# A two-block attention and expert kernel: the order of its steps remade, work moved between engines, and products of zeros added on TensorE

### What is the reference?

```python
x = x + xattn0(layernorm(x), ctx_1024)        # 16 heads of 8, softmax over 77, with biases
x = x + moe0(layernorm(x))                    # 8 experts: sum over the top 2 of w * (relu(x @ w1)**2 @ w2)
x = x + xattn1(ctx_1024, layernorm(x))        # softmax over 77, + decoded, then a layernorm with gamma and beta
x = x + block(layernorm(x))
# xattn1: nan scores -> -inf, nan attention -> 0, nan values -> 0
# block(src):
q = rope(src @ Wq); k = rope(src @ Wk_c @ Wk); v = src @ Wv_c @ Wv     # 16 heads of 8, 512 keys
y = rmsnorm(src + softmax(q @ k.T / sqrt(8)) @ v @ Wo) * norm1_w
shared = swiglu(y @ W_shared_in) @ W_shared_out
routed = sum_e(w_e * (swiglu(y @ W1_shared) @ W2_experts[e]))          # gated, top 2 of one group of 4
out = rmsnorm(y + shared + routed) * norm2_w
```

### What does the change do?

The list of steps is remade, with the fills for the first scores ahead of the load of `f0y` (the experts' second weights), and sequence 1's first attention ahead of sequence 0's experts. The places that borrow a `pairs_ps` buffer change with it. The layernorms' scaling goes from ScalarE to VectorE, as a subtraction and a multiplication, which leaves out GpSimd's product of mean and factor. All squares of the experts are ScalarE's; before, VectorE had half. The sum and splitting of the rotated queries and keys (`SUM_ON_POOL`) go from VectorE to GpSimd, with the casts on ScalarE. Every second guard (a maximum with zero on the probabilities of layer 1) goes from GpSimd to VectorE. Constants are set by memsets alone, those of `Vc` and `mcat` on VectorE. TensorE gets `products`: matmuls of the zeros by the constant `ones` with 512 columns, whose results are never read. They stand at the start (8 of them), and ahead of the steps listed: for an entry of MISC_PLACES they go to `misc_ps`, after the reading of its last contents; for one of OWN_PLACES to the buffer that the step itself then overwrites. The last number of an entry says how many.

```diff
-    LOAD f0, FILL c0, LOAD f0y, STAT n0 0, FILL q1, FILL q0, STAT n0 1, CKV 0, NORM n0 0, XT n0 0, NORM n0 1, QS 0 0,
...
+    LOAD f0, LOAD rows, FILL q0, FILL c0, LOAD wb, FILL q1, FILL k0, STAT n0 0, NORM n0 0, STAT n0 1, CKV 0,
+    NORM n0 1, XT n0 0, QS 0 0, XT n0 1, QS 0 1, SMAX 0 0 0 0, SMAX 0 0 1 0, SMAX 0 0 2 0, SMAX 0 0 3 0, SMAX 0 0 4 0,
+    SMAX 0 0 5 0, SMAX 0 0 6 0, SMAX 0 0 7 0, MCH 0 0 0, SMAX 0 1 0 0, MTR 0 0 0, SMAX 0 1 1 0, LOAD f0y,
+    SMAX 0 1 2 0, SMAX 0 1 3 0, SMAX 0 1 4 0, SMAX 0 1 5 0, ST 0 0 0 0, ST 0 0 1 0, SMAX 0 1 6 0, ST 0 0 2 0,
+    ST 0 0 3 0, SMAX 0 1 7 0, PV 0 0 0 0, OC 0 0 0, ST 0 0 4 0, ST 0 0 5 0, MCH 0 1 0, MTR 0 1 0, OTR 0 0 0,
...
-ACT_SQUARES = {("FH", b, e) for b in range(B) for e in range(1, E, 2)}
+ACT_SQUARES = {("FH", b, e) for b in range(B) for e in range(E)}
 ACT_MAX_ROWS = set()
 
-SUM_ON_POOL = False
+SUM_ON_POOL = True
+
+DVE_GUARDS = {("ST", 1, b, p, 0) for b in range(B) for p in range(1, HP, 2)}
+
+
+
+MISC_PLACES = """
+    SMAX 0 1 6 0 1, ST 0 0 3 0 1, PV 0 0 3 0 2, ST 1 0 2 0 6, PV 1 0 0 0 3, ST 1 1 0 0 1, SMAX 2 0 1 0 2,
+    SMAX 2 0 1 1 2, SMAX 2 0 1 3 1, ST 1 1 1 0 2, ST 1 1 2 0 2, SMAX 2 0 2 0 2, ST 1 1 4 0 2, SMAX 2 0 2 3 2,
+    SMAX 2 0 3 2 5, SMAX 2 0 3 3 2, ST 1 1 6 0 2, MTR 2 0 0 2, PV 1 1 2 0 3, ST 2 0 0 2 2, SMAX 2 0 4 0 2,
+    ST 2 0 1 2 2, SMAX 2 0 5 0 1, ST 2 0 2 2 2, SMAX 2 0 7 1 2, SMAX 2 0 7 2 2, SMAX 2 0 7 3 3, OTR 2 0 0 2,
+    SMAX 2 1 1 0 1, SMAX 2 1 1 2 1, SMAX 2 1 1 3 1, ST 2 0 5 2 1, ST 2 0 5 3 1, ST 2 1 1 1 1
+"""
+OWN_PLACES = """
+    CKV 0 18, QS 0 0 3, XT n0 1 5, QS 0 1 3, SMAX 0 0 0 0 10, MTR 0 0 0 5, MTR 0 1 0 1, OTR 0 0 3 1, XT n2 0 5,
+    QS 1 0 3, MTR 1 0 0 2, XT n2 1 22, XT n4 0 2, SMAX 1 1 0 0 8, MTR 1 1 0 7, SMAX 2 0 0 0 8, MTR 2 0 0 2,
+    ST 2 0 0 0 3, XT n4 1 1, ST 2 0 4 0 1, OP 2 1 3
+"""
+FIRST_PRODUCTS = 8
...
             def STAT(step, kind, b):
                 pool.wait_ge(*after("NORMSTATS", kind, b))
-                power = tt(rstd[b][:, :], var[b][:, :], minus_half, ALU.pow)
-                if kind[0] == "n":
-                    link(power)
-                    power = tt(shift[b][:, :], nmean[b][:, :], rstd[b][:, :], ALU.mult)
-                power.then_inc(done["RSTD"], 1)
+                tt(rstd[b][:, :], var[b][:, :], minus_half, ALU.pow).then_inc(done["RSTD"], 1)
...
             def ST(step, layer, b, p, kt):
-                if layer != 1:
+                if layer != 1 or step in DVE_GUARDS:
                     return
                 n = prob_turn[layer, b, p // 2, kt]
                 pool.wait_ge(*pairs.read(step))
                 heads = pT[n % PT_BUFS][0:C, 2 * (p % 2):2 * (p % 2) + 2, :]
-                pool.tensor_scalar(heads, heads, 0.0, None, ALU.max).then_inc(done["GUARD"], 1)
+                pool.tensor_scalar(heads, heads, 0.0, None, ALU.max).then_inc(done["GUARDP"], 1)
...
             pool.memset(zeros[:, :].bitcast(U32), 0)
-            link(pool.memset(ones[:, :], 1.0))
-            pool.wait_ge(loaded["consts"], 16)
-            pool.tensor_scalar(ones[:, :], ones[:, :], col["three"], None, ALU.mult).then_inc(planes_set, 1)
-            for l in range(2):
-                for b in range(B):
-                    last = pool.memset(Vc[l][b][0:C, :, :], 0.0)
-            link(last)
-            for l in range(2):
-                for b in range(B):
-                    last = pool.memset(Vc[l][b][0:C, :, DH:DH + 1], 1.0)
-            last.then_inc(zeroed, 1)
-            for i in range(2):
-                last = pool.memset(mcat[i][:, :].bitcast(U32), 0)
+            link(pool.memset(ones[:, :].bitcast(U32), 0))
+            link(pool.memset(ones[0:3 * DH, :], 1.0))
+            pool.memset(ones[64:64 + 3 * DH, :], 1.0).then_inc(planes_set, 1)
+            pool.wait_ge(planes_set, 1)
+            for b in range(B):
+                pool.memset(V[b][:, :, :, DH + 1:VW], 0.0)
+                last = pool.memset(V[b][:, :, :, DH:DH + 1], 1.0)
             last.then_inc(zeroed, 1)
             for step in schedule:
                 if step[0] in parts:
                     parts[step[0]](step, *step[1:])
-                if step == ("NORM", "n0", 1):
-                    for b in range(B):
-                        last = pool.memset(V[b][:, :, :, :], 0.0)
-                    link(last)
-                    for b in range(B):
-                        last = pool.memset(V[b][:, :, :, DH:DH + 1], 1.0)
-                    last.then_inc(zeroed, 1)
...
+            small_steps = [s for s in schedule if "misc" in psum_uses(s)]
+
+            def products(to, n):
+                for _ in range(n):
+                    mm(to, zeros[:, 0:P], ones[:, :])
+
+            def keep_awake(step):
+                if step in MISC_PRODUCTS:
+                    before = [s for s in small_steps if schedule.index(s) < schedule.index(step)]
+                    if before:
+                        pe.wait_ge(*misc.read(before[-1]))
+                    products(misc_ps[:, :], MISC_PRODUCTS[step])
+                if step in OWN_PRODUCTS:
+                    unit = psum_uses(step)[0]
+                    wait_free(pairs if unit == "pairs" else misc, step)
+                    products(pair_ps(step)[:, 0, :] if unit == "pairs" else misc_ps[:, :], OWN_PRODUCTS[step])
...
+            pe.wait_ge(planes_set, 1)
+            products(misc_ps[:, :], FIRST_PRODUCTS)
             pe.wait_ge(loaded["consts"], 16)
             pe.wait_ge(consts_cast, 1)
             for step in schedule:
                 if step[0] in parts:
+                    keep_awake(step)
                     parts[step[0]](step, *step[1:])
...
-            def NORM(step, kind, b):
-                if kind[0] != "n":
-                    return
-                src, dst = NORMS[kind]
-                act.wait_ge(*after("RSTD", kind, b))
-                for t in range(T):
-                    ins = nc.scalar.activation(dst[b][:, t, :], src[b][:, t, :], ACT.Identity,
-                                               bias=shift[b][:, t:t + 1], scale=rstd[b][:, t:t + 1])
-                ins.then_inc(done["NORM"], 1)
...
             def NORM(step, kind, b):
-                if kind[0] == "n":
-                    return
                 src, dst = NORMS[kind]
                 dve.wait_ge(*after("RSTD", kind, b))
+                if kind[0] == "n":
+                    for t in range(T):
+                        ins = V_.tensor_scalar(dst[b][:, t, :], src[b][:, t, :], mv[b][:, t, 0:1], rstd[b][:, t:t + 1],
+                                               ALU.subtract, ALU.mult)
+                    ins.then_inc(done["NORM"], 1)
+                    return
                 for t in range(T):
                     ins = V_.scalar_tensor_tensor(out=dst[b][:, t, :], in0=src[b][:, t, :], scalar=rstd[b][:, t:t + 1],
...
+            def ST(step, layer, b, p, kt):
+                if step not in DVE_GUARDS:
+                    return
+                n = prob_turn[layer, b, p // 2, kt]
+                dve.wait_ge(*pairs.read(step))
+                heads = pT[n % PT_BUFS][0:C, 2 * (p % 2):2 * (p % 2) + 2, :]
+                V_.tensor_scalar(heads, heads, 0.0, None, ALU.max).then_inc(done["GUARDD"], 1)
 
...
+            for layer in range(2):
+                for b in range(B):
+                    V_.memset(Vc[layer][b][0:C, :, DH + 1:VW], 0.0)
+                    V_.memset(Vc[layer][b][0:C, :, DH:DH + 1], 1.0)
+            for i in range(2):
+                last = V_.memset(mcat[i][:, :].bitcast(U32), 0)
+            last.then_inc(blanked, 1)
```

More of the change, by code:

```diff
@@ L47 @@
 ROWS0 = 2
-COLS = ("bq0", "bk0", "bq1", "bk1", "three")
+COLS = ("bq0", "bk0", "bq1", "bk1")
 ORDER = """
-    LOAD f0, FILL c0, LOAD f0y, STAT n0 0, FILL q1, FILL q0, STAT n0 1, CKV 0, NORM n0 0, XT n0 0, NORM n0 1, QS 0 0,
[L54 to L97, removed]
@@ new lines @@
+    PV 0 0 1 0, OC 0 0 1, ST 0 0 6 0, ST 0 0 7 0, OTR 0 0 1, PV 0 0 2 0, OC 0 0 2, FILL c1, ST 0 1 0 0, ST 0 1 1 0,
+    PV 0 0 3 0, OC 0 0 3, ST 0 1 2 0, ST 0 1 3 0, OTR 0 0 2, OTR 0 0 3, PV 0 1 0 0, XT z0 0, OC 0 1 0, ST 0 1 4 0,
+    ST 0 1 5 0, OP 0 0, STAT n1 0, PV 0 1 1 0, OC 0 1 1, ST 0 1 6 0, ST 0 1 7 0, OTR 0 1 0, OTR 0 1 1, PV 0 1 2 0,
+    OC 0 1 2, NORM n1 0, CKV 1, XT n1 0, PV 0 1 3 0, OC 0 1 3, OTR 0 1 2, FH 0 0, FH 0 1, RT 0, RTE 0, OTR 0 1 3,
+    FH 0 2, FH 0 3, FY 0 0, XT z0 1, FY 0 1, FH 0 4, OP 0 1, FH 0 5, FH 0 6, STAT n1 1, NORM n1 1, FH 0 7, XT n1 1,
@@ new lines @@
+    FY 0 2, FY 0 3, STAT n2 0, NORM n2 0, FH 1 0, RT 1, FH 1 1, XT n2 0, QS 1 0, RTE 1, FH 1 2, FY 1 0, FH 1 3, ZQ 0,
+    SMAX 1 0 0 0, SMAX 1 0 1 0, SMAX 1 0 2 0, SMAX 1 0 3 0, SMAX 1 0 4 0, FILL k1, SMAX 1 0 5 0, SMAX 1 0 6 0,
+    SMAX 1 0 7 0, ZQ 1, FH 1 4, MCH 1 0 0, MTR 1 0 0, FY 1 1, ST 1 0 0 0, ST 1 0 1 0, ST 1 0 2 0, ST 1 0 3 0,
+    ST 1 0 4 0, PV 1 0 0 0, OC 1 0 0, OTR 1 0 0, ST 1 0 5 0, FH 1 5, PV 1 0 1 0, OC 1 0 1, ST 1 0 6 0, ST 1 0 7 0,
```

(44 more changed lines are left out.)

23 lines of the change are left out of this document (11 added, 12 removed).

### Where does the old version spend its time?

How to read it: one execution, slowest core, us unless ns; L and a number is a source line. 1 busy time by engine, 2 the same in 40 slices (tenths; PEclk the granted TensorE clock), 3 DMA queues, 4 the chain that set the end, 5 groups by cost and what they waited for, 6 DMA issues and landing times.

```text
span 378.2 us, 4711 instructions
## 1 busy us (share of the span) xinstructions
PE 290.9 (77%) x1678; PEld 130.5 (35%) x1678; DVE 262.2 (69%) x653; ACT 163.8 (43%) x210; POOL 77.0 (20%) x67
## 2 busy tenths in 40 slices
...
DMA packets 13447, 16.33 MB, mean 43 GB/s; under 512 B 3568, under 2 KB 12016, under 8 KB 13040
## 3 DMA queue, kind: packets, MB, share of 16 engines
...
HBM read 6.46 MB, written 0.52 MB: 18 GB/s over the span
## 4 chain that ended last, share of the span: by engine, by line
PE 48%; DVE 24%; issue 8%; ACT 8%; DMA 6%; SPq 3%; POOL 2%; POOLq 0%; DVEq 0%; ACTq 0%
PE pairs_ps L553 33%; DVE mx L1027 12%; PE out_ps L553 10%; ACT pT L837 4%; DMA qT<-qpl 3%; DVE mx L1031 3%; SPq L426 3%; PE misc_ps L553 2%; PE misc_ps L567 2%; DMA qT<-mpl 2%; DVE turned L918 1%; ACT XN L791 1%; DVE rest L918 1%; ACT oT L857 1%; PE misc_ps L704 1%
## 5 line engine op out<-in xcount | busy, mean ns | idle before, releaser
L837 ACT ACTIVATE pT<-pairs_ps 128x1024 f32<-128x1024 f32 (+1 forms) x96 | 94.1, 1025 | 71.3 <-PE pairs_ps L553 70.9
L1027 DVE TENSOR_REDUCE mx<-pairs_ps 128x2 f32<-128x1024 f32 x64 | 74.3, 1217 | 4.4 <-PE pairs_ps L553 3.9
L471 POOL TENSOR_TENSOR rstd<-var,consts 128x4 f32<-128x4 f32 x14 | 14.2, 1017 | 239.5 <-DVE var L939 133.9
L553 PE MATMUL pairs_ps<-experts,hid 128*128 128x128 f32 (+1 forms) x352 | 61.9, 334 | 0.0
L503 POOL TENSOR_SCALAR pT<-pT 77x1024 f32<-77x1024 f32 x16 | 44.0, 2764 | 46.3 <-ACT pT L837 46.3
L553 PEld LDWEIGHTS pairs_ps<-experts,hid 128*128 128x128 f32 x352 | 44.9, 192 | 16.2 <-issue 16.2
L553 PE MATMUL pairs_ps<-XT,experts 128*128 128x512 f32 x96 | 45.7, 620 | 0.3 <-ACT XT L783 0.2
L553 PE MATMUL out_ps<-pT,V 128*32 128x512 f32 x256 | 37.0, 667 | 0.1
L553 PE MATMUL pairs_ps<-kT,qT 64*128 64x512 bf16 x128 | 27.8, 466 | 9.0 <-DVE mx L1027 3.6
L1031 DVE TENSOR_REDUCE mx<-pairs_ps 128x8 f32<-128x616 f32 x32 | 23.4, 794 | 13.2 <-PE pairs_ps L553 13.2
L553 PE MATMUL pairs_ps<-qT,kT 64*128 64x512 bf16 x128 | 24.5, 409 | 6.3 <-DVE mx L1027 3.9
...
## 6 DMA issues: line engine op xcount, KB each, us to landing
...
```

The costliest lines, as they stand in the source:

```text
L471: return pool.tensor_tensor(out, a, c, op)
L553: return nc.tensor.matmul(out, lhsT, rhs, start=start, stop=stop)
L837: nc.scalar.activation(pT[n % PT_BUFS][0:rows_, 2 * (p % 2):2 * (p % 2) + 2, :], pair_ps(step)[0:rows_, :, :], ACT.Exp, scale=SCALE[layer] ...
L1027: V_.tensor_reduce(mx[k][:, t, :, p % n], ps[:, :, :], AX.X, ALU.max).then_inc(pairs.read_sem(step), 1)
```

### What were the times without the change?

| quantity | value |
|---|---|
| profiled execution, whole | 379.97 us |
| its span | 378.2 us |
| TensorE matmul busy | 290.9 us (77%), 1678 matmuls |
| VectorE busy | 262.2 us (69%) |
| ScalarE busy | 163.8 us (43%) |
| GpSimd busy | 77.0 us (20%) |
| mean granted TensorE clock | 0.881 |
| chain that ended last | PE 48%, DVE 24%, issue 8%, ACT 8%, DMA 6% |

### Did it help?

Change in run time: -2.6%.

The changed kernel takes 369.65 us in the median of 11 runs (366.95 to 372.52), the kernel before 378.5 us beside it. The ratio is 0.9742, with a 95% interval of 0.9702 to 0.9781: 8.9 us faster, where 18 were forecast. All ratios here leave out runs more than 1.5% above a kernel's fastest; for kernels whose times scatter the median of all runs is given too.

What follows compares the result with a forecast made beforehand. The kernel was taken as bound in turn by TensorE waiting for loads and stacked planes, by half clock, and by VectorE. Sum: 378.9 - 4 - 7 + 3 - 5 - 2 - 4 + 1 = 361 us, range 349 to 373.

Steps and rivals of the forecast that it cites:

- The start: First score products waiting for the stacked queries' copy: a later one-megabyte expert-weight load and earlier fills take off 4 us.
- The clock: TensorE at 160-180 and 200-220 us: full instead of half clock takes off about 4 us and 3 us.
- products that run over: Zero products stand mostly in waits that exist anyway; 3 us is allowed for those that run over.
- VectorE relieved: Rotations and squares leave VectorE, norm pieces and guards come back: net about 8.6 us, 5 of them where VectorE bounds.
- Guards: GpSimd needs 2764 ns a guard; halving its share removes waits in the second attention, about 2 us.
- norms: Norms without ScalarE's 484 ns pieces shorten four chains by about 1 us each: 4 us.
- The order: The remade order of steps: no size given, only "plus or minus what the remade order does" after the sum.
- The stated way to a slower kernel: Longer rotation route and obstructing zero products cost 3 us at each of eight waits, 385 us; slower by over 2%: 0.06.

### Why was the prediction right in direction and too high in size?

**The outcome and its main cause.** The change made the kernel 8.9 us faster (378.5 to 369.65 us, ratio 0.9742). The cause that the runs isolate is the zero products within the remade order: without them the changed kernel took 378.5 us in the median of ten runs, against 378.7 us for the kernel before. By the medians the remade order and the moved work together brought nothing, and the products the whole 8.8 us. The split is less sure than that: the ten runs scattered from 370.4 to 384.9 us, and by the two fastest alone (370.4 and 374.4) the products would be worth about 3 us and the order with the moved work 6. The products' results are never read, and what the traces show of their effect is TensorE's clock: the granted clock was 1.00 against 0.72 without them between 120 and 140 us, and 1.00 against 0.50 between 200 and 220. That the clock is the whole of it isn't shown. They don't bring it by themselves either: the 141 later products put into the kernel before made it slower, 387.5 us.

**The forecast** was 361 us with a range of 349 to 373. The time lies in the range; the gain was half of the 18 us summed. That it came so near is in part luck: 9 of these us, at the start and on VectorE, didn't come, two moved parts turned out to be needed far beyond their price, and the order wasn't in the sum.

**The start (forecast -4 us): wrong sign.** The step said that the fills sent earlier and the late one-megabyte load would free the DMA engines for the stacked queries. The first scores began at 27.24 us instead of 25.7. The queries' last plane was ready sooner, 16.84 us instead of 20.23, but its stacking took longer: the scores began 10.4 us behind the plane instead of 5.5, and the median copy landed after 6.5 us instead of 4.3. The load that stands "later" in the list is an issue by ScalarE, which had nothing to do in between, so it went out at 17.06 us, in the midst of the copies, while the smaller one (640 KB) that went out there before had moved to the front. That the copies lost their time to it was not tried by itself. Nor do the 47 early products explain it: in three kernels without them the first scores began at 24.45, 24.71 and 27.23 us. With these 47 left out and all others kept the kernel took 367.1 us, which can't be told from 369.65.

**The clock (forecast -7, and +3 for products that run over): the mechanism borne out as far as the traces go, the size too small.** It netted -4 in the sum and 8.8 us in the medians. The step read the time at half clock rightly and took off only what VectorE would leave. In the remade order the stretch from the first maxima of the last attention to the end shrank from 189.0 us without products to 184.0 with them, and 6.6 us more had been gained ahead of it. Both numbers are from one execution each, and the one without products was among the slowest of its ten. Some 4 us of its loss only differ from execution to execution: another kernel with the same instructions up to 149 us got through its first attention 4.4 us faster, and in it the value products, eight at a time, went over from 1.94 to 1.06 us some 8 us earlier. Part of the step's reasoning on VectorE stands too. In the kernel before with later products the clock rose from 0.50 to 0.97 between 200 and 220 us, VectorE was busy for 19.4 of the 20 us, and from the first maxima of the last attention to the end it was still 186 us. Which products earn the gain is open: with only the 47 around the start of the last attention the median was 372.0 us, but the clock between 200 and 220 us was 0.55.

**VectorE relieved (forecast -5 us): wrong, nothing.** With the rotations put back on it VectorE was busy 10.7 us longer and the kernel took 368.3 us, no more than the changed one. The step counted busy time saved on the engine that bounds, and left out that the two rotations before the last attention are themselves what the attention waits for: 8.9 us on VectorE, 12.9 us over GpSimd and ScalarE.

**Guards (forecast -2 us) and norms (forecast -4 us): far too small, as parts of this order.** With all guards on GpSimd again the changed kernel took 380.9 us, 11 more; with the norms on ScalarE again 386.2 us, 17 more. The forecast priced a norm by its own length: 484 ns a piece. What it costs is what stands behind it: ScalarE stood 10.64 us at one norm whose statistics weren't there, and the next expert's relu began 5.2 us after its own products were done. The guards' eight in a row kept GpSimd for 21.9 us where it had 12.3.

This is one engine's queue at work: nothing passes an instruction that waits. The Trainium skill says the same in "PSUM — Partial Sum Buffer", section "Engine vs sequencer instructions": "ScalarE/VectorE/GpSimdE queues are strict FIFO". The trace agrees: the relu's input was there for 5.2 us, and it didn't pass the norm.

**The order (forecast "plus or minus"): the missing term.** The sum gave the moved work 10 us net of its own and the order none. In the order of before, with no products, the moved work took 400.0 us, 21 us more than the kernel before. In the remade order, with products but without the moved work, the kernel took 408.3 us, 39 us more than the changed one. So each half of the change alone is a heavy loss, and the remade order mostly pays for the moved work: 21.5 us (400.0 to 378.5), which ends at the starting time. Terms priced one by one from rows of the kernel before, where each operation stands in another place of its queue, can't be summed to this.

**The stated way to a slower kernel** (rotations' longer route and products in the way) was priced too high: the longer route is there, 4 us for the first pair of rotations, but the relief of VectorE made up for it, and no run shows 3 us at each of eight waits.

What stays open: how much the squares moved to ScalarE cost, which products earn the gain, whether `f0y` among the stacking copies costs the start, and what moves the clock's rise and fall. The later products cost the kernel before 7.3 us by the first maxima of its second attention; 5.9 of these were lost by the end of the experts' first products, which began 3.8 us later and took 5.71 us instead of 3.67 at a granted clock of 0.83 instead of 1.00, so there the products did not hold it.
